# Gate scores inside the FFN's loop, and a softmax whose preparation, copies and scans are spread over the engines

## The edit

The sources of the edge weights' multiply and of the gap computation move into the score phase's loop. The softmax phase orders the scores by GpSimd, copies out of PSUM by ScalarE, and runs its first and last scans in four pieces. The second layer norm's result, its store, its transposes and the gate scores are made in the FFN's loop one and two trips late; the experts' weights and `x2`'s store move from the route phase to the FFN phase. `wg` and the experts' weight tiles are allocated earlier. The diff, cut to its core:

```diff
--- score_phase, vector: once a trip (4 units)
+                    if p == BODY - 2:
+                        now = g.gap[:, bass.ds(i * KEYS_A_TRIP, KEYS_A_TRIP)]
+                        nc.vector.tensor_tensor(now, g.gap[:, bass.ds(i * KEYS_A_TRIP + 1, KEYS_A_TRIP)], now,
+                                                ALU.not_equal).then_inc(gap_cut, 1)
+                dve.wait_ge(gap_cut, i + 1)
+                nc.vector.tensor_scalar(now, now, -BIG, None, ALU.mult, ALU.add, accum_out=g.breaks[:, bass.ds(i, 1)])
+                dve.wait_ge(k_free, i * BODY + 2 * BODY)
+                trip_scores = g.scores[:, bass.ds(i * BODY * UNIT, BODY * UNIT), :]
+                trip_ew = g.ew[:, bass.ds(i * BODY * UNIT, BODY * UNIT)][:, :, None]
+                nc.vector.tensor_tensor(trip_scores, trip_scores, bcast(trip_ew, [P, BODY * UNIT, HEADS]),
+                                        ALU.mult).then_inc(weighed, 1)
...
+            dve.wait_ge(keys_in, 16)
             add_edges(0, 0, 0)
--- score_phase, scalar (was on sync, after all loads)
+            act.wait_ge(keys_copied, KEY_BATCHES)
+            act.wait_ge(cleared, 2)
+            act.dma_start(g.gap[HEADS:P, 0:1], g.gap[0:P - HEADS, CHUNK:CHUNK + 1]).then_inc(keys_in, 16)
--- softmax_phase
+        UP = ((0, 1), (1, 3), (3, 7), (7, BATCHES))
+        DOWN = ((9, BATCHES), (5, 9), (2, 5), (0, 2))
+        LATE = [b for lo, hi in DOWN for b in reversed(range(lo, hi))]
+        @block.gpsimd
+        def _(pool):
+            for b in range(BATCHES):
+                nc.gpsimd.tensor_copy(in_turn[:, 4 * b:4 * b + 4, :, :], by_chunk[:, 4 * b:4 * b + 4, :, :]).then_inc(ordered, 1)
-            for c in range(CHUNKS):
-                nc.vector.tensor_tensor(in_turn[:, :, c, :], by_chunk[:, c, :, :],
-                                        bcast(ew[:, c, :, :], [P, CHUNK_STEPS, HEADS]), ALU.mult).then_inc(weighted, 1)
-            link(nc.vector.tensor_tensor(bwd[:], gap[:, 1:], gap[:, 0:CHUNK], ALU.not_equal))
-            link(nc.vector.tensor_scalar(gap[:, 0:CHUNK], bwd[:], -BIG, None, ALU.mult, ALU.add, accum_out=ends[:, 1:2]))
-            for b in range(BATCHES):
-                dve.wait_ge(turned, b + 1)
-                nc.vector.tensor_copy(sT_flat[:, b * 512:(b + 1) * 512], tps[b % 2][:]).then_inc(taken, 1)
+            link(nc.vector.tensor_reduce(out=ends[:, 1:2], in_=g.breaks[:], op=ALU.add, axis=AX.X))
+            for lo, hi in UP:
+                cols = slice(lo * 512, hi * 512)
+                dve.wait_ge(taken, hi)
+                link(nc.vector.tensor_tensor_scan(fwd[:, cols], gap[:, cols], sT_flat[:, cols],
+                                                  -BIG if lo == 0 else fwd[:, lo * 512 - 1:lo * 512], ALU.add, ALU.max))
...
+            for lo, hi in DOWN:
+                cols = slice(lo * 512, hi * 512)
+                link(nc.vector.tensor_tensor_scan(bwd[:, cols][:, ::-1], gap[:, 1 + lo * 512:1 + hi * 512][:, ::-1],
+                                                  fwd[:, cols][:, ::-1],
+                                                  carry[:, 1:2] if hi == BATCHES else bwd[:, hi * 512:hi * 512 + 1],
+                                                  ALU.add, ALU.max))
+                nc.vector.tensor_tensor(sT_flat[:, cols], sT_flat[:, cols], bwd[:, cols], ALU.subtract).then_inc(max_ready, hi - lo)
-            link(nc.vector.tensor_tensor(sT_flat[:], sT_flat[:], bwd[:], ALU.subtract))
-            for b in range(BATCHES):
-                dve.wait_ge(back, b + 1)
-                nc.vector.tensor_copy(by_chunk[...], tps[b % 2][...]).then_inc(back_taken, 1)
--- softmax_phase, scalar
+            for b in range(BATCHES):
+                act.wait_ge(turned, b + 1)
+                nc.scalar.copy(sT_flat[:, b * 512:(b + 1) * 512], tps[b % 2][:]).then_inc(taken, 1)
+            for n, b in enumerate(LATE):
+                act.wait_ge(max_ready, n + 1)
                 nc.scalar.activation(sT_flat[:, ...], sT_flat[:, ...], ACT.Exp).then_inc(exp_ready, 1)
+                if n >= 2:
+                    put_back(n - 2)          # nc.scalar.copy(by_chunk[...], tps[n % 2]), after `back`
--- ffn_phase, sync
+            with sp.Fori(1, HALF) as i:
+                load(i)                      # xs, as before
+                store_x2(i - 1)              # g.acc -> out
+                store(i - 1)                 # xg -> xn_d
--- ffn_phase, vector: trip(i)
             norm(i + 1); gain(i + 1)
+            scale(i - 1)                     # reciprocal, scalar_tensor_tensor of 128x2
+            take_gates(i - 2)                # tensor_copy(g.gs, gate_ps) of 128x16
             ...                              # part, x2, y_done as before
+            take_xgT(i - 1)                  # tensor_copy(xgT, tp) of 128x512
             ...                              # bn_stats as before
+            variance(i)                      # six operations of 128x2
--- ffn_phase, scalar: trip(i)
             hidden(i)                        # 8 Gelu, as before
+            final_norm(i - 1)                # Sqrt 128x2, two Identity 128x256 into xg
--- ffn_phase, scalar, ahead of the loop
+            act.dma_start(g.w1...), act.dma_start(g.w2...), act.dma_start(g.b1...), act.dma_start(g.b2...)
--- ffn_phase, tensor: trip(i)
             ...                              # h(i), turn(i + 1)
+            gates(i - 2)                     # 4 matmuls 128x128 by 128x8
             ...                              # y(i)
+            turn_final(i - 1)                # 4 transposes of xg into tp
--- route_phase: gone are norm_pair, turn, take_xT, gates, take_gates (25 pairs),
---              the experts' weight loads and the stores of x2 and xn; ranking as before
```

More of the change, by code:

```diff
@@ L758, in link, with pass_on @@
                 dve.wait_ge(chain, count[0])
-            ew = g.ew[:, 0:STEPS].rearrange("p (c j) -> p c j", j=CHUNK_STEPS)[:, :, :, None]
-            for c in range(CHUNKS):
-                nc.vector.tensor_tensor(in_turn[:, :, c, :], by_chunk[:, c, :, :],
-                                        bcast(ew[:, c, :, :], [P, CHUNK_STEPS, HEADS]), ALU.mult).then_inc(weighted, 1)
-            link(nc.vector.tensor_tensor(bwd[:], gap[:, 1:], gap[:, 0:CHUNK], ALU.not_equal))
-            link(nc.vector.tensor_scalar(gap[:, 0:CHUNK], bwd[:], -BIG, None, ALU.mult, ALU.add, accum_out=ends[:, 1:2]))
-            for b in range(BATCHES):
-                dve.wait_ge(turned, b + 1)
-                nc.vector.tensor_copy(sT_flat[:, b * 512:(b + 1) * 512], tps[b % 2][:]).then_inc(taken, 1)
[L770 to L777, removed]
+            def pass_on(turn, step):
                 dve.wait_ge(row_ready, turn + 1)
@@ L785, in sweep @@
                 link(nc.vector.memset(swept[:, :, edge:edge + 1], -BIG))
-                e, s = enter[:].rearrange("o h c -> o (h c)"), swept[:].rearrange("o h c -> o (h c)")
-                link(nc.vector.tensor_tensor_scan(way(e), way(s), way(e), -BIG, ALU.add, ALU.max))
+                e, s = (ap[:].rearrange("o h c -> o (h c)")[:, ::step] for ap in (enter, swept))
+                link(nc.vector.tensor_tensor_scan(e, s, e, -BIG, ALU.add, ALU.max))
                 link(nc.vector.memset(shifted[:], -BIG))
@@ L797, in sweep @@
                 link(nc.vector.tensor_copy(carry[:, turn:turn + 1], row_ps[:, 256:257]))
[L798 to L803, removed]
+            nc.vector.memset(gap[:, CHUNK:], -BIG).then_inc(last_gap, 1)
+            link(nc.vector.tensor_reduce(out=ends[:, 1:2], in_=g.breaks[:], op=ALU.add, axis=AX.X))
[4 more added lines that the diff above has]
+                                                  -BIG if lo == 0 else fwd[:, lo * 512 - 1:lo * 512], ALU.add, ALU.max))
+            nc.vector.tensor_copy(ends[:, 0:1], fwd[:, CHUNK - 1:CHUNK]).then_inc(ends_ready, 1)
+            pass_on(0, 1)
+            link(nc.vector.tensor_tensor_scan(fwd[:], gap[:, 0:CHUNK], sT_flat[:], carry[:, 0:1], ALU.add, ALU.max))
             dve.wait_ge(gap_ready, 16)
@@ L815, in _ @@
-            dve.wait_ge(back_taken, BATCHES)
+            link(nc.vector.tensor_tensor_scan(bwd[:, ::-1], gap[:, 1:CHUNK + 1][:, ::-1], fwd[:, ::-1], -BIG, ALU.add, ALU.max))
+            nc.vector.tensor_copy(ends[:, 0:1], bwd[:, 0:1]).then_inc(ends_ready, 1)
+            pass_on(1, -1)
+            for lo, hi in DOWN:
[5 more added lines that the diff above has]
+                nc.vector.tensor_tensor(sT_flat[:, cols], sT_flat[:, cols], bwd[:, cols], ALU.subtract).then_inc(max_ready, hi - lo)
@@ L843, in _ @@
                 nc.tensor.matmul(row_ps[:, 256:257], shifted[0:1, :], g.ones[0:1, 0:1], start=True, stop=True).then_inc(carry_ready, 1)
[L844 to L847, removed]
+            pe.wait_ge(taken, BATCHES)
+            for n, b in enumerate(LATE):
+                pe.wait_ge(exp_ready, n + 1)
+                if n >= 2:
+                    pe.wait_ge(back_taken, n - 1)
                 for j in range(4):
```

(154 more changed lines are left out.)

125 lines of the change are left out of this document (32 added, 93 removed).

## The computation

```python
scores = einsum('ehd,ehd->eh', q[dst], k[src] + (ef @ We + be)[:, None, :]) * scale
scores = scores * ew[:, None]                     # edge weight
m = segment_max(scores, dst)                      # maximum of each destination's edges
ex = exp(scores - m[dst])
attn = ex / segment_sum(ex, dst)[dst]
...                                               # attention output, x1
x2 = x + x1 + beta * (gelu(layernorm(x1) @ W1 + b1) @ W2 + b2)
xn = layernorm(x2)
gate_scores = xn @ Wg + bg                        # 256 -> 8 experts
_, idx = top_k(gate_scores, 2)
...                                               # the two chosen experts' FFN is added to x2
```

## The kernel as it stood

| what | value |
|---|---|
| time, median of 3 runs (lowest to highest) | 2997.42 us (2995.81 to 2998.89) |
| the profiled execution's own time, its span | 2999.88 us, 2998.1 us |
| busy share of the span: TensorE, VectorE, ScalarE, GpSimd | 79%, 58%, 39%, 45% |
| 110 us of the softmax phase (1270 to 1380): VectorE, TensorE, ScalarE, GpSimd busy | 101.00, 15.86, 4.21, 0.00 us |
| softmax phase, copies after the first transposes (L769), 13 of them | 8.6 us, mean 688 ns, 2.1 us idle before them |
| softmax phase, exponentials (L825), 13 of them | 6.9 us, mean 615 ns |
| GpSimd add of 128x512 numbers (L1029) | mean 1271 ns |
| one trip of the FFN, start to start of its first matmul (2269.95 to 2284.20) | 14.25 us |
| last copy of gate scores (L1404) starts at; the last output add of the FFN's loop (L1201) starts at | about 2496.0 us; 2383.73 us |

### One profiled run, no edit

How to read it: one execution, slowest core, us unless ns; L and a number is a source line. 1 busy time by engine, 2 the same in 40 slices (tenths; PEclk the granted TensorE clock), 3 DMA queues, 4 the chain that set the end, 5 groups by cost and what they waited for, 6 DMA issues and landing times. The chain is left out here.

```text
span 2998.1 us, 46499 instructions
## 1 busy us (share of the span) xinstructions
PE 2366.3 (79%) x9899; PEld 1833.4 (61%) x9900; DVE 1753.8 (58%) x2355; ACT 1165.6 (39%) x2551; POOL 1360.0 (45%) x1617
## 2 busy tenths in 40 slices
PE   1997777777777777613999999769999846899998
PEld 1655555554555545412767777558888745788887
DVE  6656667676767667697777777662333317322222
ACT  0223223232333333203999999643333321233332
POOL 2017777777777777601444444230000000477776
PEclk9997777878787777856999999999999956999999
DMA  6229999999999999902888888620000170244444
GB/s 136 94 104 331 340 340 339 343 339 341 339 338 343 335 339 341 302 0 71 251 252 253 253 252 254 201 73 15 17 21 17 45 248 27 49 71 70 71 72 60
DMA packets 457342, 576.31 MB, mean 192 GB/s; under 512 B 51267, under 2 KB 390805, under 8 KB 457191
## 3 DMA queue, kind: packets, MB, share of 16 engines
q0 software_dynamic: 88624, 248.91, 28.1%
q1 hardware_dynamic: 258735, 218.07, 24.0%
q10 hardware_dynamic: 109959, 109.07, 10.4%
HBM read 425.17 MB, written 150.71 MB: 192 GB/s over the span
## 5 line engine op out<-in xcount | busy, mean ns | idle before, releaser
L560 POOL DMA_INDIRECT x_or_keys<-kv_table,k_stage x832 | 789.5, 949 | 257.9 <-issue 231.7
L696 PE MATMUL q_ps<-r,onehotT 128*128 x1664 | 568.7, 502 | 103.5 <-ACT onehotT L628 102.3
L963 PE MATMUL sum_ps<-v_rows,onehot_v 128*128 128x264 f32 x1984 | 474.0, 392 | 59.7 <-ACT onehot_v L899 55.1
L696 PEld LDWEIGHTS q_ps<-r,onehotT 128*128 128x128 f32 x1664 | 398.5, 251 | 188.5 <-issue 120.5
L963 PEld LDWEIGHTS sum_ps<-v_rows,onehot_v 128*128 128x128 f32 x1984 | 362.7, 190 | 170.7 <-ACT onehot_v L899 101.1
L579 DVE TENSOR_TENSOR x_or_keys<-x_or_keys,ep_ps 128x1024 f32<-128x1024 f32 x208 | 253.5, 1219 | 252.1 <-DMA x_or_keys<-kv_table,k_stage 248.7
L894 ACT ACTIVATE far_v<-iota_row,place_v 128x128 bf16<-128x128 f32 x992 | 314.0, 387 | 48.2 <-POOL place_v L912 27.8
L925 DVE TENSOR_TENSOR v_rows<-v_rows 128x1024 f32<-128x1024 f32 x248 | 303.2, 1223 | 37.1 <-DMA v_rows<-v_by_step 23.4
L634 ACT COPY k_stage<-src 128x4 int32 x204 | 39.4, 193 | 707.6 <-DVE x_or_keys L579 692.3
L586 DVE TENSOR_TENSOR x_or_keys<-x_or_keys,q_ps 128x1024 f32<-128x1024 f32 x208 | 252.6, 1214 | 70.3 <-PE q_ps L696 68.5
L680 PE MATMUL ep_ps<-we,ef 128*128 128x64 f32 x832 | 156.8, 318 | 158.1 <-DVE x_or_keys L579 142.9
(11 more groups left out here) (265 smaller groups left out, 2877.9 us busy)
## 6 DMA issues: line engine op xcount, KB each, us to landing
v_rows<-v_by_step SPq DMA_DIRECT2D x248, 512.0 KB, 4.4
v_by_step<-x_or_keys ACTq DMA_DIRECT2D x208, 512.0 KB
ef<-in_ef_t SPq DMA_DIRECT2D x832, 32.0 KB
x_or_keys<-kv_table,k_stage POOLq DMA_INDIRECT x832
kv_table<-x_or_keys SPq DMA_DIRECT2D x50, 256.0 KB, 2.0
expert_w<-in_E SPq DMA_DIRECT2D x2, 4096.0 KB, 19.6
out<-r SPq DMA_DIRECT2D x1, 6528.0 KB, 23.3
x_or_keys<-in_x SPq DMA_DIRECT2D x1, 6400.0 KB, 27.3
```

The source lines that it names most:

```text
L560: nc.gpsimd.indirect_dma_start(out=k[:, p, s, :], out_offset=None, in_=a.kv_d, in_offset=bass.IndirectOffsetOnAxis(ap=stage[:, p, s:s + 1] ...
L696: last = nc.tensor.matmul(q_ps[p % 2][:, s * D:(s + 1) * D], onehotT[:, p % 2, s, :], g.q[:, bass.ds(win, 1), :].rearrange("p o d -> p (o ...
L963: last = nc.tensor.matmul(sum_ps[r][:, 0:ACC], onehot[:, r, s, :], v[:, r, s, :], start=(s == 0), stop=(s == UNIT - 1))
```

## Timing with the edit

Change in run time: -2.5%.

The changed kernel takes 2923.63 us (median of 4 runs, 2923.02 to 2925.07) against 2998.15 us for the kernel before (median of 4 runs, 2995.81 to 3003.24): a ratio of 0.975, 95% interval 0.9733 to 0.9767, 74.5 us less. The forecast was 2907 us, range 2875 to 2945. The profiled span fell from 2998.1 to 2921.2 us.

What follows compares the result with a forecast made beforehand. It took softmax as one VectorE chain, the FFN as bound by TensorE and the gate stage by hand-overs; 35 + 60 - 3 - 2 = 90 us saved gave 2907 us, range 2875 to 2945.

Steps and rivals of the forecast that it cites:

- bound by hand-overs between engines: Route phase's gate stage: 105 us with 59.82 us of TensorE work at clock 0.50, said to be limited by its hand-overs.
- The score phase's additions vanish in VectorE's idle time: Score phase: three small operations a trip and the earlier wait for keys vanish in 252.1 us idle; 0 to 5 us allowed.
- The softmax phase gives 35 us: Softmax phase: copies and first scan take some 22 us instead of 47, and overlap at the end saves about 10.
- The gate work costs the FFN's loop 30 us and 5 of waits: FFN loop: TensorE's gate work moves in, halved by the fast clock, adding 30 us, plus 5 for waits.
- the slower path that was feared: New norm and second table load stall TensorE 4 us a trip, score loop slows 1: about 3050 us; chance of slower 0.04.
- A tail of 12 us stays: Behind the FFN's loop: a tail of about 9 us remains, about 12 with the phase start included.
- The experts' weights, loaded as the FFN begins, may cost 3 us through ScalarE's issues and the late `xs`: FFN's start: loading the experts' weights there may cost 3 us, through ScalarE's issues and the late `xs`.
- 60 were forecast: FFN and route phases: net gain from moving the gate work, 107 - 35 - 12 = 60 us.
- the term of 107 us: Route phase: the gate stage's 107 us go when its work moves into the FFN's loop.

## Looking back

### Why the prediction was right, and where a step of it failed

**The cause of the gain.** The kernel became 74.5 us faster, in two parts that add up. The softmax's rebuilding with the work put into the score phase's loop, alone, gave 29.3 us. The gate scores' move into the FFN's loop, with the experts' loads and the stores, alone, gave 45.5 us. The second part is the larger, and its main cause isn't the one forecast, which was that the stage is bound by hand-overs between engines. The old gate stage of 100 us held a stall of 41 us that had nothing to do with gate scores: SyncE issued the two 4 MB loads and the 1 MB load of the experts' weights and biases and the 6.5 MB store of `x2` ahead of the stores of normalized rows, and ScalarE waited 45.3 us for the first of these stores, with its four buffers full. Issuing these transfers, and a small store of zeros with them, behind the stores of normalized rows in the old kernel, and changing nothing else, took it from 2998.7 to 2955.1 us: 43.6 us, nearly as much as the whole move. The change undid that stall and built a second one: the same loads, put ahead of the FFN's loop on ScalarE's queue, held ScalarE for 27.7 us and TensorE's first matmul for 24.7. With them on SyncE the changed kernel takes 2901.2 us, 22.4 us less than with them on ScalarE. What the move of the gate work alone is worth, with neither stall, follows from both: 2955.1 - 29.3 = 2925.8 us for the old order with the new softmax, against 2901.2, some 25 us. So the second part is about 43.6 us from the stall undone, 25 from the move and 22.4 lost to the new stall, 46 in all against 45.5 measured. These sums assume that the parts add up as the two halves do.

**Where it was right.** The forecast was 2907 us, 91 below the time before, in a range of 2875 to 2945.

- *The score phase's additions vanish in VectorE's idle time.* They do, within a few us. They are 48.6 us of VectorE work. With 35.9 us more put into the same loop, the idle time before its first pass fell from 233.8 to 207.7 us, and the kernel took 2928.0 us, 4.3 more, with overlapping intervals. The trace's 2 us of gain in this phase can't be told from scatter either: in the three traces with the old code the phase's last head sum began between 1263.9 and 1270.8 us, in the six with the new code between 1268.2 and 1270.5.
- *The softmax phase gives 35 us.* Right in mechanism, 5 too high: 30.1 us in the trace. Its first part fell from 47.2 to 24.4 us (22 were forecast: 12 for the copies and 6.5 for the last piece of the scan, which make 18.5; they took 17.7 and 6.6), its last from 33.4 to 26.5 (10 us of gain forecast, 7 measured), and the two scans and two carries between them stayed. The copies on GpSimd, taken as 0.9 us each, last 0.61 when nothing is beside them and averaged 1.15 here, because VectorE's scans held them up.
- *The gate work costs the FFN's loop 30 us and 5 of waits.* Measured from the loop's first matmul to its last output add, it is 30 us: 389.3 against 359.1. A steady trip went from 14.25 to 15.58 us: four transposes (0.44), eight passes of gates (0.82), and 0.07 of waits, so the 5 us of waits didn't come. Nor did the slower path that was feared, TensorE stalled by the new norm for 4 us a trip (its terms, 100 and 52 us on top of 2907, make 3059 us and not 3050). The clock halved the price as forecast: 1.00 (2.4 GHz) was granted in the loop, 0.50 (1.2 GHz) in the old stage.
- *A tail of 12 us stays.* It is 13.1 us.

**The step that failed.** "The experts' weights, loaded as the FFN begins, may cost 3 us through ScalarE's issues and the late `xs`." They cost 24.7 us, which is more than the whole gap of 17 us to the measured time. With the four loads issued by SyncE the first matmul came 3.0 us after the first normalized rows, as before the change. The forecast named ScalarE's issues and took them to be short. That the time still fell into the range is in part luck: the move of the gate work gave more than was forecast (99.7 us out of the stages behind the FFN's loop, 30.2 more in the loop, a net of 69.5 where 60 were forecast), and this made up for almost half of the miss. The trace of the kernel before had the answer: on SyncE the same four issues lasted 26.1 us (0.43, 4.27, 14.92 and 6.51). The Trainium skill's page "DMA: Bandwidth & Descriptors", section "Issuing engines are not separate DMA queues", says that issuing from several engines saves only the sequencer's time, "which is usually small relative to the DMA itself". This case is an exception to that "usually": the four issues took 27.7 us, the second 4 MB landed 27.0 us after its issue began, and moving the issues to another engine gave back 22.4 us though the same bytes moved.

A second reading was wrong without harm to the sum: that the old gate stage was "bound by its hand-overs". For 41 of its 100 us it was bound by a queue, and for the 54 us behind that TensorE was busy 53.4 at clock 0.50. Since the whole stage went, the term of 107 us was right whatever filled it; but whoever believes in hand-overs moves the work, and whoever sees the queue moves a few lines. With the queue's stall gone, the stage took 58.0 us from its first copy of gate scores to its last, and TensorE was busy throughout, at clock 0.50.

**Why an issue is long.** It isn't the load's own shape. A load of 16 KB in pieces of 4 bytes took 14.84 us to issue behind the two loads of 4 MB, and 0.43 us on the queue that had only small ones ahead of it; the 1 MB behind it, left on the full queue, then took 16.71 instead of 6.49. In the old kernel a store of 128 KB took 18.13 us to issue behind the store of 6.5 MB; in the changed kernel the same store, behind small ones only, took 0.35 us. If each issue cost the time of its own descriptors, the changed kernel with the 16 KB load on SyncE would have taken 2909 us; it took 2921.4. How much a queue takes before an issue waits was not measured.

### What to carry to other kernels

Before moving bulk loads or blaming hand-overs for a slow stage, look at the rows of the DMA queues in the timeline: an issue row of 5 to 18 us stops the whole stream of its engine, whatever stands behind it. Put large transfers behind the small ones that someone waits for, or on the queue of an engine with nothing to do, never ahead of a loop on an engine that the loop needs. And when a busy share is low in a stage (59.82 of 105 us here), ask whether the idle time is spread or one block: here removing one gap of 41 us gave 43.6 us, and moving the gate work some 25 (by the sum above).

### What the runs showed of the hardware

- Loads of 16 KB and 1 MB issued behind 8 MB on the same queue held the issuing engine for 21 us (14.84 and 6.49), and a store of 128 KB behind 6.5 MB for 18.13 us. The 16 KB load on the other queue was issued in 0.43 us, and the 128 KB store behind small transfers in 0.35 us.
- A VectorE scan with two operands in SBUF holds up GpSimd's copies from SBUF. Beside scans of 1.4, 2.65 and 4.49 us, 13 copies took 14.3 us with one of 4.73; with no scan beside them 7.3 us in all, none over 0.617. That is what the Trainium skill says under "Who interferes with whom" in "SBUF — State Buffer": a VectorE instruction with two SBUF inputs contends with a GpSimd instruction that reads SBUF. Despite that the scan in pieces ended 1.7 us sooner here than the scan in one piece.
- A second table load of ScalarE a trip, 1.28 us like the first, cost the FFN's loop next to nothing (0.07 us of waits a trip): ScalarE had 4.2 us of idle time left in a trip ahead of its first table load.
